# Eight fetch slots instead of four in the expert stage of a four-layer graph kernel

### What does this kernel compute?

```python
logits = jnp.mean(x, axis=1) @ Wr + br                 # one row per graph, 8 experts
routing_weights = softmax(logits)
scale = jnp.where(expected_loads > capacity, capacity / expected_loads, 1.0)
routing_weights = softmax(routing_weights * scale)
top_w, top_i = jax.lax.top_k(rw_tok, 2)                # the same for all nodes of a graph
top_w = softmax(top_w)
h = gelu(einsum('nd,edf->enf', xf, W1) + b1)           # D = 128, F = 256
y = einsum('enf,efd->end', h, W2) + b2
out = layer_norm(einsum('ne,end->nd', w_dense, y) + x, gamma, beta)
return x + out                                         # only the two chosen experts of a graph count
```

### What was edited?

The last stage gets eight slots. The first lies in WEXP as before, one in SLOT3, two in WORK, four in XN3 (free by then). A tile's slot is now chosen by its place in the group and the parity of the group; fetch and copy for tile n wait for the second product of tile n - 8. Each slot has a semaphore of its own, so TensorE waits for a count by pairs of groups. The router's tables now share memory with the gelu results behind the two WORK slots. The number of copies, their sizes and who makes them stay.

```diff
-        SLOT = [v.rearrange("p (k w) -> p k w", k=2 * TOPK)
-                for v in (WORK[:, 0:2048].bitcast(F16), SLOT3[:].bitcast(F16))]
-        SLOT = [WEXP[:, 0:4, 0:2 * PIECE], WEXP[:, 4:8, 0:2 * PIECE]] + SLOT
-        d = Carve(WORK[:, 2048:])
+        d = Carve(WORK[:, :])
+        SLOT = [WEXP[:, 0:4, 0:2 * PIECE], SLOT3[:].bitcast(F16).rearrange("p (k w) -> p k w", k=2 * TOPK)]
+        SLOT += [d.take(2 * TOPK, 2 * PIECE, dt=F16) for _ in range(2)]
+        SLOT += [XN3[:, i * 16:(i + 1) * 16, :].rearrange("p a b -> p (a b)").bitcast(F16).rearrange("p (k w) -> p k w", k=2 * TOPK) for i in range(4)]
+        SLOTS = 2 * PER
+        assert len(SLOT) == SLOTS
+        gelu_at = d.at
...
-        r = Carve(WORK[:, 2048 + d.at:])
+        assert d.at <= WORK_WORDS
+        r = Carve(WORK[:, gelu_at:])
...
-        fetched = [sem(f"D_fetched_{t}") for t in range(PER)]
+        fetched = [sem(f"D_fetched_{t}") for t in range(2 * PER)]
...
                     for t in range(PER):
-                        reached(sp, DD["y"], g.tile(t) - 3)
+                        reached(sp, DD["y"], g.tile(t) - SLOTS + 1)
+                        slot = g.parity * PER + t
                         for k in range(FETCHED):
-                            sp.dma_start(SLOT[t][:, k], expert_weights(experts[k][t])).then_inc(fetched[t], 16)
+                            sp.dma_start(SLOT[slot][:, k], expert_weights(experts[k][t])).then_inc(fetched[slot], 16)
...
-                reached(dve, DD["y"], g.tile(t) - 3)
-                nc.vector.tensor_copy(SLOT[t][:, FETCHED], expert_weights(e)).then_inc(DD["copied"], 1)
+                reached(dve, DD["y"], g.tile(t) - SLOTS + 1)
+                nc.vector.tensor_copy(SLOT[g.parity * PER + t][:, FETCHED], expert_weights(e)).then_inc(DD["copied"], 1)
...
-                pe.wait_ge(fetched[t], (g.n + 1) * FETCHED * 16)
+                slot = g.parity * PER + t
+                pe.wait_ge(fetched[slot], (g.half + 1) * FETCHED * 16)
```

More of the change, by code:

```diff
@@ L329, in build @@
         R_ONEHOT = r.take(TOPK, P)
-        assert 2048 + d.at + r.at <= WORK_WORDS
+        assert r.at <= 2048
         w_near, w_late = sem("weights_near"), sem("weights_late")
@@ L1687, in d_hidden @@
                     for c in range(FCH):
-                        w = [SLOT[t][:, k, i + c * P:i + (c + 1) * P] for i in W1_AT]
+                        w = [SLOT[slot][:, k, i + c * P:i + (c + 1) * P] for i in W1_AT]
                         last = product(PS[:, t % 2, (c * 2 * TOPK + k) * NODES:(c * 2 * TOPK + k + 1) * NODES], w, x, start=False, stop=(k == 2 * TOPK - 1 and c == FCH - 1))
@@ L1698, in d_out_product @@
                     for c in range(FCH):
-                        w = [SLOT[t][:, k, i + c * D:i + (c + 1) * D] for i in W2_AT]
+                        w = [SLOT[g.parity * PER + t][:, k, i + c * D:i + (c + 1) * D] for i in W2_AT]
                         last = product(PS[:, 2 + t % 2, k * NODES:(k + 1) * NODES], w, (D_GH[t][:, c, k], D_GL[t][:, c, k]), start=False, stop=(k == 2 * TOPK - 1 and c == FCH - 1))
```

### Where does the old version spend its time?

The page is one execution under the profiler, slowest core; times in us unless marked ns, Lnnn a source line. Parts: engine busy times, 40 slices in busy tenths (PEclk is TensorE's granted clock), DMA queues, the critical chain, the costliest instruction groups (busy, mean ns, idle before and its releaser), DMA issues. The chain is left out here.

```text
span 883.9 us, 24084 instructions
## 1 busy us (share of the span) xinstructions
PE 722.0 (82%) x7911; PEld 504.0 (57%) x7911; DVE 573.7 (65%) x1894; ACT 526.0 (60%) x1091; POOL 381.7 (43%) x408
## 2 busy tenths in 40 slices
PE   2999999999499999379999925799883888888882
PEld 1566666666223333146666614577773888888872
DVE  4688888886535554645555526999964576776652
ACT  2677777777557776168777704676752454555541
POOL 4565666564106667500000048787510044444434
PEclk9999999999689999689999965655555999999996
DMA  3911110100001111246666711111002788888871
GB/s 90 239 31 36 36 36 18 35 19 1 24 1 34 40 36 43 77 162 232 235 230 235 269 42 48 32 36 34 22 1 97 268 302 296 299 299 299 306 276 36
DMA packets 99701, 107.23 MB, mean 121 GB/s; under 512 B 18444, under 2 KB 63412, under 8 KB 99640
## 3 DMA queue, kind: packets, MB, share of 16 engines
q1 hardware_dynamic: 94576, 97.28, 32.3%
q0 software_dynamic: 4096, 8.40, 3.2%
q10 hardware_dynamic: 968, 0.79, 0.3%
HBM read 20.71 MB, written 14.16 MB: 39 GB/s over the span
## 5 line engine op out<-in xcount | busy, mean ns | idle before, releaser
L558 POOL TENSOR_TENSOR WORK<-WORK,NEGH 128x4 f32<-128x4 f32 (+1 forms) x144 | 115.9, 808 | 212.1 <-DVE WORK L972 135.5
L632 POOL DMA_INDIRECT WORK<-rows_out,POS x64 | 63.2, 988 | 164.5 <-DMA rows_out<-XN 147.0
L911 ACT ACTIVATE PS<-PS 128x512 f32<-128x512 f32 x64 | 37.8, 591 | 89.9 <-PE PS L1417 89.9
L1203 DVE TENSOR_TENSOR XN<-XN 128x512 f16<-128x512 f32 x72 | 49.8, 692 | 54.8 <-ACT XN L832 54.8
L770 ACT ACTIVATE WORK<-X,WORK 128x128 f32<-128x128 f32 x128 | 52.6, 489 | 31.2 <-DVE WORK L988 31.0
L616 POOL DMA_INDIRECT rows_in<-XN,POS x64 | 62.3, 973 | 18.7 <-issue 17.4
L736 ACT ACTIVATE WORK<-PS 128x512 f16<-128x512 f32 x64 | 38.2, 597 | 51.7 <-PE PS L1417 51.2
L1674 PE MATMUL PS<-CHOSEN,EBIAS 128*128 (+1 forms) x192 | 43.3, 281 | 31.3 <-DMA WEXP<-WEXP 21.9
L1371 DVE TENSOR_TENSOR WORK<-PS,WORK 128x512 f16<-128x512 f32 x64 | 44.0, 688 | 36.8 <-ACT WORK L913 36.6
L829 ACT ACTIVATE XN<-PS,FB 128x512 f32<-128x512 f32 x72 | 48.8, 678 | 27.9 <-PE PS L1417 27.9
L966 DVE BATCH_NORM_STATS2 WORK<-X 128x6 f32<-128x128 f32 (+1 forms) x256 | 55.5, 279 | 13.0 <-DMA WORK<-adj 10.2
(11 more groups left out here) (294 smaller groups left out, 2710.4 us busy)
## 6 DMA issues: line engine op xcount, KB each, us to landing
WEXP<-WEXP SPq DMA_DIRECT2D x96, 256.0 KB, 2.4
WORK<-WEXP SPq DMA_DIRECT2D x72, 288.0 KB, 2.5
WORK<-WEXP SPq DMA_DIRECT2D x48, 256.0 KB, 2.5
SLOT<-WEXP SPq DMA_DIRECT2D x48, 256.0 KB, 2.4
XN<-rows_in SPq DMA_DIRECT2D x72, 64.0 KB, 1.8
rows_out<-XN SPq DMA_DIRECT2D x18, 256.0 KB, 2.9
X<-x SPq DMA_DIRECT2D x16, 256.0 KB, 2.8
out<-WORK SPq DMA_DIRECT2D x16, 256.0 KB, 2.5
```

What stands on the lines that cost most here:

```text
L558: nc.gpsimd.tensor_tensor(dst, src, NEGH[:, 0:k], ALU.pow).then_inc(s_out, 1)
L632: nc.gpsimd.indirect_dma_start(out=C_Y[g.parity][:, t], out_offset=None, in_=ROWS_OUT[:, :], in_offset=bass.IndirectOffsetOnAxis(ap=POS[:, ...
L1203: nc.vector.tensor_tensor(S_HL[q.parity][:, c], S_H[:, c], S_HH[q.parity][:, c], ALU.subtract).then_inc(S["h_lo"], 1)
```

### What were the times without the change?

| | before |
|---|---|
| median of 3 runs | 880.44 us |
| the profiled execution | 885.73 us |
| its span | 883.9 us |
| TensorE matmul busy | 722.0 us (82%) |
| VectorE / ScalarE / GpSimd busy | 573.7 / 526.0 / 381.7 us |
| granted TensorE clock, mean | 0.878 |
| fetches of the last stage | 192 DMAs of 256 KB (96 into WEXP, 48 into WORK, 48 into SLOT3) |
| first and last issue of a fetch | 678.2 and 858.1 us after the start |

### Did it help?

Change in run time: -0.78%.

Twenty runs of each kernel give a median of 878.57 us (870.81 to 883.36) after and 884.62 us (878.83 to 891.72) before. The medians lie 6.1 us apart; the measured ratio is 0.9922, 95% interval 0.9898 to 0.9946, so 0.8% or 6.9 us faster. The baseline had been 880.44 us over the first three of these runs; it is 884.62 us over twenty. The profiled execution after took 874.83 us, its span is 872.8 us.

A forecast was written before the change was run, and what follows sets the result against it. The prediction took SyncE's serial work, about 10.6 us a group, as the limit once the slot wait goes. 16 groups x 0.7 us = 11 us off gave 869 us, range 860 to 875 us.

The forecast's parts named there:

- The main cause: Last stage, fourth tile's fetch: waiting for tile n - 8 removes SyncE's slot wait, which closes a loop with TensorE; 11 us off.
- SyncE becomes the limit: Steady last stage: without the slot wait SyncE still needs about 10.6 us a group, more than TensorE's 9.7 us.
- the slot wait: SyncE's wait for TensorE before the fourth tile's fetch: some 0.7 us a group, from 10.6 us in 14 waits.
- SyncE's own work: SyncE's issues and gaps in the last stage, not removed by the change: about 10.6 us a group.
- The forecast of 11 us: Gain over the last stage: 16 groups x 0.7 us, all on the path to the end.
- TensorE's pace: TensorE's time for a last-stage group without its wait for fetches: 11.29 - 1.6 = 9.7 us.
- the forecast's other branch: Last stage: if part of the 2.24 us gap is a hidden wait, TensorE limits; 26 us off, 855 us.
- The way to the slower side: Output store: SyncE waits for GpSimd and holds the next fetches, half a microsecond a group later; 888 us, slower chance 0.04.

### Why was the prediction wrong in size and right in kind?

It forecast 869 us (860 to 875) and got 878.57 us. The direction held; the size and the range didn't.

**The main cause, and it was the one forecast.** The change lets the fetches run eight tiles ahead instead of four, and SyncE's wait for a free slot goes. Before, the fetch of a group's fourth tile waited 0.57 us (3.4 us in six groups) for TensorE, and that wait closed a loop: store, register loads, the next fetches, their landing, TensorE. Without it the rhythm, the time from one group to the next in the steady part, fell from 11.29 to 10.91 us, and the kernel took 0.9922 of its time. With the wait put back in the eight-slot layout the rhythm was 11.35 us and the kernel took 886.7 us against 888.2 us of the kernel before, a ratio of 0.9986: the depth of the fetches is the whole gain, and the new places of the slots give nothing that this run could show (0.9960 to 1.0012).

**SyncE becomes the limit: right.** After the change SyncE shows no wait in the steady part, and TensorE still waits 1.3 us a group for fetches. The Trainium skill, page "Perfetto Trace Analysis", section "What 'DMA-bound' means", lists the issuing engine's sequencer, its track solid with DMA slices, among the things that can be the bound. The trace agrees in part: 7.83 us of issues fill most of a group of 10.88 us, but the other 3.05 us are gaps, and about half of these are three register loads (303, 615 and 627 ns). Fetches of half the bytes left the rhythm at 10.51 us a group with the DMA engines at 0.53 of their time, so the engines' bandwidth wasn't what held it.

**The terms that failed.** The prediction took 0.7 us a group as the slot wait, from 10.6 us in 14 waits, and took all of it off each of 16 groups. One of the 14 was a wait of 3.0 us outside the steady rhythm, which ends at 836.5 us and not at 850 us. It lies between these two rows of SyncE's timeline before:

```profile
840.93 1.81 SPq L511 DMA_DIRECT2D WORK<-WEXP  x3
845.89 1.79 SPq L511 DMA_DIRECT2D SLOT<-WEXP  x3
```

Without it the waits are (10.6 - 3.0) / 13 = 0.58 us. And the prediction took SyncE's own work as 11.29 - 0.7 = 10.6 us a group, unchanged by the change. It measured 10.9 us. The gap in front of the fourth tile's fetches was 0.69 us with the wait, and the gaps between tiles are 0.20 to 0.22 us without one, so only some 0.5 us could go. The gap behind the store, in which registers are loaded, grew: 2.24 us before, 2.34 and 2.44 us after. Together a group got 11.29 - 10.91 = 0.4 us shorter, not 0.7 us. That 16 x 0.4 = 6.4 us lies near the 6.9 us measured is partly luck, since only ten groups run in this rhythm. The forecast of 11 us was 1.6 times the 6.9 us.

**The baseline.** The forecast was counted from 880.44 us, the median of three runs. Over twenty runs the same kernel has 884.62 us. Of the 9.6 us between 869 and 878.57 us, 4.2 us come from that; the other 5.4 us are gain that didn't come.

**TensorE's pace, taken as 9.7 us a group once it waits for no fetch: not reached, since VectorE came first.** With SyncE's register loads left out TensorE waited for no fetch, yet the rhythm stayed at 10.53 us and the kernel took 867.0 us against 888.2 us. VectorE reads expert numbers too, about 1.07 us each time, between the statistics of a group and the weighting that TensorE waits for. With these reads left out as well the rhythm was 9.18 us and the kernel took 853.0 us against 886.5 us. So the forecast's other branch, 16 x 1.6 = 26 us, was out of reach of the runs that lightened the fetches alone: at best they came to 10.51 us a group, 0.4 us below the 10.91 us. Moving the output store from SyncE to ScalarE gave 10.65 us a group, with TensorE waiting for VectorE and for no fetch, and 878.5 us against 888.2 us, not told apart from the change alone.

**The way to the slower side didn't come about.** SyncE, further ahead, was to wait at the store for GpSimd's output and to hold the next fetches behind it. In the profile after, the store waits for GpSimd only at the end, behind the last fetch, where it holds no fetch up:

```profile
838.53 8.54 SPq L516 DMA_DIRECT2D XN<-WEXP  x12
847.11 20.55 SPq L520 DMA_DIRECT2D out<-WORK  x4
```

With SyncE's register loads left out it did wait there in every steady group, 11.6 us in six, but the rhythm was shorter all the same and TensorE waited for no fetch.

**Where the rest of the gain lies.** Of the 8.5 us that the stage is shorter in the two profiles, the ten steady groups hold 4.2 us (113.1 to 108.9 us). The four groups ahead of them went from 45.2 to 42.9 us, the two behind with the tail from 47.4 to 45.3 us; before the change SyncE had waited for slots 6.1 us there. The two kernels without SyncE's register loads bear this out: with four and with eight slots the rhythm is the same (10.51 and 10.53 us), yet the stage takes 194.0 and 188.8 us, and the kernels took 0.9879 (876.1 us against 886.5 us) and 0.9780 (867.0 us against 888.2 us) of the kernel before. The stages are single executions and the intervals of the two ratios just touch, so some 4 us for the depth at the two ends is an estimate.

### What carries over to other kernels?

A buffer added to break a wait is worth that wait at most, up to the next engine in line: sum that engine's own issues and gaps over one period, price the steady groups and the ends apart, and look for the second limit before pricing the first. Here four slots without SyncE's register loads reached 10.51 us a group, and eight slots with them 10.91 us, so in the steady rhythm shortening the serial work of the issuing queue was worth more than depth; over the whole kernel the two weren't told apart (0.9879 and 0.9922 of the kernel before). Register loads on a compute engine's queue count like work of that engine, though the busy time doesn't show them: VectorE was busy 43 of 63 us when its loads held the rhythm at 10.53 us.

### What did the runs show of the hardware?

- The time of a register load differed by engine and with the DMA traffic. With whole fetches it was 297 to 887 ns on SyncE (median 453 ns) and 900 to 1241 ns on VectorE (median 1172 ns); with half ones 297 to 564 ns on SyncE (median 302 ns) and 584 to 969 ns on VectorE (median 786 ns). The mean rate of the transfers doesn't settle it: with the store moved to ScalarE, at 0.87 of the DMA engines' time, SyncE's median was 614 ns and VectorE's loads took 525 to 1707 ns. The Trainium skill, page "DMA: Bandwidth & Descriptors", section "Latency and other measured facts", gives a floor of about 600 ns for a `tensor_load`; SyncE's shortest here, 297 ns, lie well below it, and so do most of its medians.
- Issuing a fetch took SyncE the same time for half the bytes: a median of 500 ns into XN3 for 128 KB and 508 ns for 256 KB. With the matrices named at build time it was 607 ns for 256 KB; why isn't shown.
- The transfers, nearly all of them copies from SBUF to SBUF, held 374 GB/s over 63 us once their issues came without long gaps; in the changed kernel the mean was 312 GB/s with the best slices at 384 GB/s.
